# A graph layer and graph attention on eight cores: where the first adjacency chunks and the late features are loaded

**Profiler page.** One profiled execution on the slowest core, in us unless ns is written; L12 is line 12 of the kernel. 1 busy time (PEld: TensorE's weight loads), 2 busy tenths in 40 slices (PEclk: granted clock), 3 DMA queues, 4 the chain that ended last, 5 costly groups with the idle time before them and its releaser, 6 DMA issues.

```text
span 253.1 us, 4015 instructions; the slowest of 8 cores (245.9 to 253.1 us)
## 1 busy us (share of the span) xinstructions
PE 222.8 (88%) x1486; PEld 206.2 (81%) x1486; DVE 164.4 (65%) x295; ACT 150.2 (59%) x375; POOL 55.0 (22%) x58
## 2 busy tenths in 40 slices
PE   7599999999999999999819999999997849997670
PEld 6599888888898888899819999889996749987560
DVE  2458798736634643255337896665868996899764
ACT  3347726945769854799869436723451559977600
POOL 1039999100000000000000430000403303580011
PEclk9679999999999999999968999999999986999975
DMA  6999659999999999999999998899999993920002
GB/s 152 294 339 312 195 181 309 315 347 333 335 315 303 325 326 300 308 331 347 335 342 343 304 370 312 276 315 325 352 317 329 340 373 114 392 88 0 0 10 85
DMA packets 11660, 69.54 MB, mean 275 GB/s; under 512 B 1266, under 2 KB 1906, under 8 KB 4594
## 3 DMA queue, kind: packets, MB, share of 16 engines
q1 hardware_dynamic: 11634, 69.21, 82.1%
HBM read 68.68 MB, written 0.52 MB: 273 GB/s over the span
## 4 chain that ended last, share of the span: by engine, by line
PE 43%; DMA 23%; DVE 19%; ACT 8%; issue 3%; POOL 2%; SPq 0%; DVEq 0%; POOLq 0%; ACTq 0%
DMA raw<-in_adj_t 21%; PE ps L670 14%; PE ps L609 10%; PE ps L682 10%; PE ps L698 5%; DVE least L1295 4%; DVE at L1225 2%; DMA xk<-in_x_t 2%; ACT counted_edges L1022 2%; DVE xT_lo L1217 2%; ACT xT_hi L981 1%; DVE raw L1275 1%; POOL hid L508 1%; ACT sc L1073 1%; DVE pT_lo L1359 1%
## 5 line engine op out<-in xcount | busy, mean ns | idle before, releaser
L682 PE MATMUL ps<-hid,at 128*128 128x256 f32 x512 | 64.2, 287 | 6.4 <-DVE at L1225 6.4
L682 PEld LDWEIGHTS ps<-hid,at 128*128 128x128 f32 x512 | 63.1, 196 | 7.2 <-issue 6.0
L1225 DVE TENSOR_SCALAR at<-raw 128x2048 fp32r<-128x2048 f32 x32 | 42.2, 1326 | 31.3 <-DMA raw<-in_adj_t 19.4
L670 PE MATMUL ps<-hid,at 128*128 128x512 f32 x256 | 59.2, 390 | 0.0
L1022 ACT ACTIVATE counted_edges<-raw 128x512 uint8<-128x512 f32 x64 | 39.7, 622 | 28.6 <-DVE raw L1275 28.5
L670 PEld LDWEIGHTS ps<-hid,at 128*128 128x128 f32 x256 | 47.7, 188 | 9.7
L1022 ACT ACTIVATE counted_edges<-at 128x512 uint8<-128x512 f32 x72 | 44.7, 622 | 13.3 <-DVE at L1225 11.9
L545 POOL TENSOR_TENSOR rstd<-xmean,consts 128x4 f32<-128x4 f32 (+1 forms) x5 | 4.0, 802 | 140.9 <-DVE xmean L1318 140.9
L508 POOL TENSOR_TENSOR hid<-hsum,hid 128x512 fp32r<-128x512 f32 x16 | 28.6, 1830 | 14.8 <-ACT hid L990 14.8
L1275 DVE TENSOR_SCALAR raw<-raw 128x2048 f32<-128x2048 f32 (+1 forms) x17 | 19.8, 1163 | 14.9 <-DMA raw<-in_adj_t 14.7
L698 PE MATMUL ps<-hid,own_at 128*128 128x256 f32 x128 | 18.2, 303 | 4.7 <-DVE own_at L1269 4.6
(11 more groups left out here) (187 smaller groups left out, 322.7 us busy)
## 6 DMA issues: line engine op xcount, KB each, us to landing
raw<-in_adj_t SPq DMA_DIRECT2D x49, 1024.0 KB, 9.7
raw<-in_adj_own SPq DMA_DIRECT2D x6, 1024.0 KB, 9.1
xk<-in_x_t SPq DMA_DIRECT2D x4, 512.0 KB, 7.6
raw<-in_x_t SPq DMA_DIRECT2D x4, 512.0 KB, 12.2
sc<-in_adj_own SPq DMA_DIRECT2D x4, 512.0 KB, 9.3
raw<-in_own_t SPq DMA_DIRECT2D x3, 512.0 KB, 6.1
y<-in_own_deg SPq DMA_DIRECT2D x3, 512.0 KB, 8.4
second_in<-in_second SPq DMA_DIRECT2D x1, 770.0 KB, 15.3
```

The costliest lines, as they stand in the source:

```text
L670: last = nc.tensor.matmul(ps[:, t, :], at[:, k % AT, q, t * P:(t + 1) * P], hid[:, GT * g + q, :], start=first, stop=final)
L682: last = nc.tensor.matmul(ps[:, bank + t // 2, (t % 2) * F:(t % 2 + 1) * F], at[:, k % AT, q, t * P:(t + 1) * P], hid[:, GT * g + q, half ...
L1225: ts(at[:, k % AT], raw[:, n % RAW], 0.0, None, ALU.not_equal).then_inc(at_ready, 1)
```

**Starting point.**

| what | us |
|---|---|
| time, median of 3 runs (lowest, highest) | 257.78 (256.18, 258.48) |
| the profiled execution, its own time | 254.93 |
| its span on the slowest core (fastest core) | 253.1 (245.9) |
| TensorE busy | 222.8 (88%) |
| VectorE busy | 164.4 (65%) |
| ScalarE busy | 150.2 (59%) |
| GpSimd busy | 55.0 (22%) |
| transfers of the main queue, share of 16 engines' span | 82.1% |
| in the chain that ended last: TensorE, DMA, VectorE | 43%, 23%, 19% |

**Task.**

```python
def gnn(x, adj, W, b):
    A = (adj != 0).astype(x.dtype)            # 4096 x 4096
    hidden = x @ W + b                        # 4096 x 256
    return A @ hidden / jnp.sum(A, axis=0)[:, None]

x = layernorm(x + gnn(x, adj, W0, b0))
# attention over graphs of 64 nodes, for the first 2048 nodes
mask = same_graph
a = where(mask, (x @ Wq.T + bq) @ (x @ Wk.T + bk).T * scale, 0.0)
scores = (a + adj + adj) * where(mask, 1.0, -1e6)
x = layernorm(x + (softmax(scores) * mask) @ (x @ Wv.T + bv))
```

**Change tried.** The features of groups 4 to 7 are loaded into `x_late`, which lies in the memory of the 0/1 buffers `at`. The fifth chunk of the stream (n = 4) is loaded into `extra`, in memory that later holds the core's own 0/1 rows (`own_at`); later chunks use the four slots in turn. Chunks 0 to 4 are issued without a wait. Group 0's features are issued ahead of the weights `first`, and ScalarE and VectorE split group 0's features ahead of the weights.

```diff
         sbs("hid_s", [P, RT, 2 * F], F32R)
-        sbs("at_s", [P, AT, GT, CW], F32R)
+        sbs("fill_a", [P, AT * GT * CW - DG * KT * CW], F32)
+        x_late = sbs("x_late", [P, DG, KT * CW], F32)
         w0_hi = sbs("w0_hi", [P, KT, F], F32R)
         w0_lo = sbs("w0_lo", [P, KT, F], F32R)
-        sbs("fill_o", [P, DT * QW - 2 * KT * F], F32)
+        extra = sbs("extra", [P, GT, CW], F32)
+        sbs("fill_o", [P, DT * QW - 2 * KT * F - GT * CW], F32)
...
         def xt_in(g):
...
-                words = raw_words[:, g * KT * CW:(g + 1) * KT * CW]
+                words = x_late[:, g - DG, :]
...
         def load_wait(n):
 
-            before = n - RAW
+            before = n - RAW - (n - RAW <= RAW)
...
+        def slot_of(n):
+
+            return raw[:, (n - (n > RAW)) % RAW] if n != RAW else extra[:]
+
         def loaded(n):
-            return raw_loaded[n % RAW], 16 * (n // RAW + 1)
+            if n == RAW:
+                return extra_loaded, 16
+            m = n - (n > RAW)
+            return raw_loaded[m % RAW], 16 * (m // RAW + 1)
...
             sp.dma_start(table_i[:, 0, :], ptr[None, :]).then_inc(ptr_loaded, 16)
+            sp.dma_start(xt_in(0), x_t[0]).then_inc(xt_loaded[0], 16)
             sp.dma_start(first_in[:], first).then_inc(first_loaded, 16)
-            for g in range(GROUPS):
+            for g in range(1, GROUPS):
                 sp.dma_start(xt_in(g), x_t[g]).then_inc(xt_loaded[g], 16)
...
-                    if n >= RAW:
+                    if n > RAW:
                         sp.wait_ge(*load_wait(n))
                         if n - RAW == LAST_DEGREE:
                             sp.wait_ge(half_counted, 1)
-                    elif n >= QT:
-
-                        sp.wait_ge(xt_lo_ready, GROUPS // RAW * (n + 1))
-                    slot = raw[:, n % RAW]
+                    slot = slot_of(n)
...
-            act.wait_ge(first_loaded, 16)
-            nc.scalar.copy(w0_hi[:], w0f).then_inc(w0_split, 1)
...
             xt_hi(0)
+            act.wait_ge(first_loaded, 16)
+            nc.scalar.copy(w0_hi[:], w0f).then_inc(w0_split, 1)
             xt_hi(1)
...
-            dve.wait_ge(w0_split, 1)
-            tt(w0_lo[:], w0f, w0_hi[:].bitcast(F32), ALU.subtract).then_inc(w0_split, 1)
...
             xt_lo(0)
+            dve.wait_ge(w0_split, 1)
+            tt(w0_lo[:], w0f, w0_hi[:].bitcast(F32), ALU.subtract).then_inc(w0_split, 1)
             xt_lo(1)
...
-                if g >= GROUPS - AT:
-
-                    edges(g - GROUPS + AT, g - GROUPS + AT)
+                if g in EDGES_AT:
+
+                    edges(EDGES_AT.index(g), EDGES_AT.index(g))
```

More of the change, by code:

```diff
@@ L71, in gnn_then_graph_attention @@
     LAST_DEGREE = STREAM.index(("degree", GROUPS - 1, DG - 1))
+    EDGES_AT = (5, 6, 7)
     TURN_AT = [("product", 1, DG + 1), ("product", 1, DG + 2), ("product", 1, DG + 3), ("product", 3, 0)]
@@ L233, in own_rows @@
             if STREAM[n][2] <= DG:
-                return raw[:, n % RAW, :, 0:QW]
-            return raw[:, n % RAW].rearrange("p t w -> p (t w)")[:, 0:GT * QW].rearrange("p (t w) -> p t w", w=QW)
+                return slot_of(n)[:, :, 0:QW]
+            return slot_of(n).rearrange("p t w -> p (t w)")[:, 0:GT * QW].rearrange("p (t w) -> p t w", w=QW)
         def xt_in(g):
@@ L273, in gnn_then_graph_attention @@
         raw_loaded = [sem(f"raw_loaded{q}") for q in range(RAW)]
+        extra_loaded = sem("extra_loaded")
         at_ready = sem("at_ready")
@@ L451, in _ @@
                     if kind == "own" and g > DG:
-                        sp.dma_start(own_rows(n), own_t[g - DG - 1].rearrange("p (q w) -> p q w", w=QW)).then_inc(raw_loaded[n % RAW], 16)
+                        sp.dma_start(own_rows(n), own_t[g - DG - 1].rearrange("p (q w) -> p q w", w=QW)).then_inc(loaded(n)[0], 16)
                     elif kind != "natural":
-                        sp.dma_start(slot, adj_t[r, g]).then_inc(raw_loaded[n % RAW], 16)
+                        sp.dma_start(slot, adj_t[r, g]).then_inc(loaded(n)[0], 16)
                     else:
                         sp.dma_start(slot.rearrange("p t w -> p (t w)"),
-                                     adj_own[r, :, g * HALF:(g + 1) * HALF]).then_inc(raw_loaded[n % RAW], 16)
+                                     adj_own[r, :, g * HALF:(g + 1) * HALF]).then_inc(loaded(n)[0], 16)
                 sp.wait_ge(fin_ready, QT)
@@ L466, in _ @@
                         sp.wait_ge(at_ready, k - RAW + 1)
-                    else:
-                        sp.wait_ge(xt_lo_ready, GROUPS // RAW * (k + 1))
                     sp.dma_start(raw[:, k % RAW], adj_t[k // GROUPS, k % GROUPS]).then_inc(raw_loaded[k % RAW], 16)
@@ L562, in mask_own @@
                     u, n = i - QT, STREAM.index(("natural", i, 1))
-                    item = raw[:, n % RAW].rearrange("p t w -> p (t w)")
+                    item = slot_of(n).rearrange("p t w -> p (t w)")
                     pool.wait_ge(*loaded(n))
@@ L1014, in count_degrees @@
                     else:
-                        edges = raw[:, n % RAW]
+                        edges = slot_of(n)
                         act.wait_ge(degree_edges, DEGREES.index(n) + 1)
@@ L1224, in edges @@
                 dve.wait_ge(*loaded(n))
-                ts(at[:, k % AT], raw[:, n % RAW], 0.0, None, ALU.not_equal).then_inc(at_ready, 1)
+                ts(at[:, k % AT], slot_of(n), 0.0, None, ALU.not_equal).then_inc(at_ready, 1)
             xt_lo(0)
+            dve.wait_ge(w0_split, 1)
+            tt(w0_lo[:], w0f, w0_hi[:].bitcast(F32), ALU.subtract).then_inc(w0_split, 1)
             xt_lo(1)
@@ L1261, in degrees @@
                 def degrees(n, kind, r, g):
-                    item = raw[:, n % RAW]
+                    item = slot_of(n)
                     dve.wait_ge(*loaded(n))
```

**Effect.** Faster: a run takes 0.51% less time than it did.

The changed kernel takes 255.63 us (median of 21 runs, lowest 254.8) against 257.4 us before; the ratio is 0.9949, with a 95% interval of 0.9932 to 0.9967. It is faster by about half a per cent, 1.3 us, where 4.0 us were forecast. The time lies inside the stated range, but nearer to "no change" than to the forecast. The 1.3 us is that of the ratio; the two medians, over all executions, differ by 1.8 us. Executions in which one die ran at a much lower clock (265 us and more, with and without the change) are left out of every ratio.

The account below looks back on a forecast made before the run. The prediction took transfers to bound the kernel between 40 and 190 us. From 257.8 us it subtracted 3.0 us of transfer lead and 1.0 us for group 0's features first, giving 253.8 us, range 250.5 to 257.3.

Parts of the forecast that it names:

- Between 40 and 190 us the transfers bound the kernel: From 40 to 190 us: transfer queue 95 to 99% busy, the chain that ends last is a chunk's transfer of 12.51 us.
- The idle queue from 20 to 40 us is filled: At the start, queue 83 and 67% busy: five chunks issued at once fill 5.0 us of idle queue time.
- Of this lead about 2 us are given back, 3 us reach the stretch bound by transfers and move its end: After the start: chunk 9 onward still waits for conversions, costing about 2 us; about 3 us of lead moves the end.
- run dry briefly near 50 and 60 us: Near 50 and 60 us: the queue empties briefly as slots wait for conversions TensorE paces, giving back about 2 us.
- A lead in the stretch bound by transfers moves the end one for one: In the transfer-bound stretch: about 3 us of lead arriving there was subtracted in full, 3.0 us, from the time.
- Group 0's features first bring 1.0 us: At the start: a shorter copy and subtraction precede the first product, 1.0 us sooner, and every later stage starts from it.
- The strongest way to end not faster: From 45 to 75 us slots limit, the whole lead is given back, transfer delays to other cores eat 1.0 us: 257.8 us.

**Why the prediction was right in its direction and wrong in its size.**

Main cause of what was measured: the half per cent is the reordering's. With group 0's features ahead of the weights and nothing else changed, the kernel took 256.45 us against 257.87, ratio 0.9948; with the five early chunks and nothing else, 257.9 us, ratio 0.9977 with an interval that holds 1 (0.9938 to 1.0016); with both, 0.9949. The mean of the eight cores' spans says the same more sharply: 2.4 us less with the reordering alone, 0.8 us less with the five early chunks alone, 2.5 us less with both.

Main cause of what was missing: the queue time that the five early chunks filled was worth next to nothing, since TensorE did not wait for transfers until 121 us, and by then the lead was spent.

- *Between 40 and 190 us the transfers bound the kernel: wrong for its first part.* The queue was nearly full there, but TensorE was busy for the whole of 40 to 120 us on the slowest core before, and on no core did it wait over 0.4 us between 36 and 121 us. Its one wait for a transfer up to 140 us, 3.8 us in the mean of the cores, was the first thing there that an earlier chunk could shorten, and it measured 3.9 us with the change.
- *The idle queue from 20 to 40 us is filled: right.* Its busy share went from 83 and 67% to 102 and 94%, and 1.23 MB more had been moved by 40 us, 3.7 us of a full queue (5.0 us were forecast for the slowest core).
- *Of this lead about 2 us are given back, 3 us reach the stretch bound by transfers and move its end: this step failed.* By 100 us 0.17 MB of the lead was left, 0.5 us. The conversions of chunks 3 to 7 start within 0.3 us of where they started before (46.49 and 46.78 us, 51.81 and 52.11 us), since they wait for 0/1 buffers that TensorE's products and ScalarE's counts free, not for data. With the five early chunks alone, the load of the tenth chunk (n = 9) was issued at 49.9 us in the mean of the cores, against 49.3 before, and that of n = 21 at 91.4 against 90.8: the slots come free, and these loads are issued, no earlier. The queue was forecast to run dry briefly near 50 and 60 us; it stayed 95% busy, at a lower rate. I had seen that chunks from the ninth on wait for the same conversions as before, but charged it 2 us in place of nearly all. With two chunks of this early stretch (n = 6 and 7) cut to a quarter in the changed kernel, 1.57 MB or 4.8 us of queue time, nothing more was gained (ratio to the kernel before 0.994, the change itself 0.9942); with the same cut at n = 24 and 25, issued from 93 us on and close to TensorE's wait, the ratio was 0.9864.
- *A lead in the stretch bound by transfers moves the end one for one: wrong as well, and hidden behind the first.* The late cut of 4.8 us of queue time moved the end by about 2 us, (0.9942 - 0.9864) x 256. With it TensorE's waits between 36 and 140 us fell from 3.9 to 1.6 us in the mean of the cores, and the stretch at half clock that followed the wait on 7 of 8 cores was gone on all.
- *Group 0's features first bring 1.0 us: near in size for the metric, by a mechanism that was half seen, so in part by luck.* 1.3 us were measured with this part alone (257.87 x 0.0052). The shift was forecast for every core alike. In the mean of the cores the first product does start 0.9 us sooner. But one core of a pair starts it at 7.6 to 8.5 us and the other at 8.9 to 10.0 us (two profiles of the change), against 9.3 to 10.2 us on all before, and the metric takes the slowest core: over 11 executions of the change and 14 of the kernel before on the same chip, the mean core gained 2.5 us, the slowest 1.6. The slower core of a pair ended at 251.5 us, about where the average core ended before (251.8): it can be read so that the late core of a pair gained little and that fewer cores are left to be the last one, but this is not shown.
- *The strongest way to end not faster* named the right mechanism, slots that limit the stretch from 45 to 75 us and give the whole lead back. It had the 1.0 us of the start lost too, and that stayed.

The split of the start in the changed kernel, core 0 and then core 6 (start, duration, engine, line, operation, [idle before <- releaser]):

```profile
4.63 1.04 ACT L985 CAST xT_hi<-xk 128x1024 fp32r<-128x1024 f32 x1 [2.61 <-DMA xk<-in_x_t]
...
6.10 0.62 ACT L989 CAST w_hi<-first_in 128x512 fp32r<-128x512 f32 x1 [0.43 <-DMA first_in<-in_first]
...
7.59 0.50 PE L616 MATMUL ps<-w_hi,xT_hi 128*128 128x256 f32 x2 [0.73 <-DVE w_lo L1232]
```

```profile
5.57 1.04 ACT L985 CAST xT_hi<-xk 128x1024 fp32r<-128x1024 f32 x1 [3.56 <-DMA xk<-in_x_t]
...
8.19 0.62 ACT L989 CAST w_hi<-first_in 128x512 fp32r<-128x512 f32 x1 [1.58 <-DMA first_in<-in_first]
...
9.59 0.80 PE L616 MATMUL ps<-w_hi,xT_hi 128*128 128x256 f32 x2 [3.26 <-DVE w_lo L1232]
```

On core 0 the features are there at 4.6 us and the weights at 6.1; on core 6 at 5.5 and 8.2 us. Which core comes first differs from profile to profile. But in all five profiled executions with the reordering (two of the change, one of the reordering alone, two with chunks cut) the first products of the two cores of every pair (0-1, 2-3, 4-5, 6-7) start 0.7 to 2.4 us apart, and in the two without it (before, and with the five early chunks alone) at most 0.4 us. The Trainium skill states (HBM Reference, Specifications (TRN2)) that the two cores of a domain share its bandwidth; the times here agree with a contest of the two, but no run had one core of a pair alone, so the sharing as the reason is argued and not shown. Core 6 pays twice: its two first matmuls span 0.80 us against 0.50 on core 0, as its clock was at 1.2 GHz for 6.8 us from 8.7 us on, after TensorE had been idle for 3.26 us (0.73 us on core 0, which kept 2.4 GHz). Before, 6 of 8 cores had a stretch at half clock at the start, and with the five early chunks alone all 8; with the change 3 in its first profile and 4 in its second, with the reordering alone 5, but in the two runs with cut chunks 5 and 8. Sorted by the first product, over all seven profiles: of the 10 cores that began it before 8.3 us none had such a stretch, of the 10 that began between 8.3 and 9.0 us 7 had one, of the 36 that began later 32. The Trainium skill (TensorE: Matmul & The Clock Gate, Part 1) puts it so: "the default state is throttled, and activity releases the throttle". The counts above agree with it, and by it a core whose first product comes early enough gains more than its own shift. That the mean core gained 2.5 us with a shift of 0.9 fits this, and so does the mean granted clock of those executions, 0.957 against 0.949 before; how much of the 2.5 us the clock makes was not measured.

**What to carry to other kernels.**

A lead in a transfer queue must have somewhere to live until it is used: before counting it as time, follow it slot by slot to the stretch that waits for data, and ask at each refill whether it is the data or the consumer that frees the slot. If the consumer's times do not move, neither do the later loads. Look first for where TensorE waits at all: a full queue beside a TensorE without a gap, as here from 36 to 121 us, is not what bounds the kernel there. Cutting the same number of bytes once ahead of and once close to the wait tells cheaply what queue time is worth in each. And a gain at the start can go to some cores and not to others, as here mostly to one core of each pair, while the metric sees the slowest.

**What the runs showed that was not expected.**

- A queue that reads as busy can be slow. From 50 to 70 us the changed kernel's queue was 95% busy at 291 and 292 GB/s on its slowest core, that of the kernel before 99 to 101% at 347 and 334. In the mean of the cores it was 98% at 311 GB/s (96% at 302 in the second profile), 96% at 292 with the five early chunks alone, and 100% at 341 before. Fewer loads waited behind one another then: on core 6 the chunk n = 9, issued at 50 us, lands at 57; on core 7 before, issued at 51 us, at 61. That this is why the rate fell was not tested. The lead was given back more in GB/s than in idle share, so the share alone hides it.
- A stretch of 3.4 us at half clock near 68 to 71 us came on 4 of 8 cores in the change (2 of 8 in its second profile, 2 of 8 with the reordering alone, 3 of 8 with chunks 6 and 7 cut), and on none before, with the five early chunks alone, or with chunks 24 and 25 cut. TensorE's work there is the same. It costs 1.5 us, as the 64 products of the own rows show, core 6 after and core 7 before:

```profile
70.14 9.41 PE L705 MATMUL ps<-hid,own_at 128*128 128x256 f32 x64
```

```profile
70.01 7.92 PE L698 MATMUL ps<-hid,own_at 128*128 128x256 f32 x64
```

Why it appears is open; no run was made for it.
